# Two operands moved from SBUF to PSUM, and a loop of VectorE written out, in a two-layer graph network kernel

## What was changed

The output of ScalarE's relu in layer 0's node steps (`act_t`) and the row of column numbers with which layer 1's one-hot tiles are built (`iota1`) are put into PSUM banks 5 and 3. Bank 3 no longer takes windows of layer 1: the odd steps of a body share bank 1, and TensorE waits there for the adds of the windows of two steps before, not four. VectorE's 20-body loop over layer 1's node half is written out; those of the other engines stay loops.

```diff
-        act_t, res_t, sq = [nodes[:, i * DM:(i + 1) * DM] for i in range(4, 7)]
+        res_t, sq = [nodes[:, i * DM:(i + 1) * DM] for i in range(5, 7)]
...
-        iota1_sb = sb("iota1_sb", [P, P])
...
         ps_in = bank[5]
+        act_t = bank[5]
...
-        ps_win = [b[:, 0:S * W1N].rearrange("p (s m) -> p s m", s=S) for b in (bank[0], bank[1], bank[3], bank[4])]
-        iota1 = iota1_sb[:, :]
+        ps_win = [b[:, 0:S * W1N].rearrange("p (s m) -> p s m", s=S) for b in (bank[0], bank[1], bank[4], bank[1])]
+        iota1 = bank[3][:, 0:P]
...
# VectorE
             for it in range(NODES1_FROM, NODES1_FROM + NODES1_HEAD):
                 body1(it)
-            with dve.Fori(NODES1_FROM + NODES1_HEAD, BODIES - 1) as it:
+            for it in range(NODES1_FROM + NODES1_HEAD, BODIES - 1):
                 body1(it)
...
# TensorE, step1(g, u, it, reuse)
                 if reuse:
-                    pe.wait_ge(s_add1, (g - U + 1) * S)
+                    pe.wait_ge(s_add1, (g - (1 if u % 2 else U - 1)) * S)
...
             for g in range(U):
-                step1(g, g, 0, False)
+                step1(g, g, 0, g == U - 1)
```

## What the kernel has to compute

```python
# layer 0
xn = (x - mean) * rsqrt(var + 1e-5) * gamma + beta            # statistics over all nodes
feat = concatenate([xn[dst], xn[src] - xn[dst]], axis=-1)
msg = relu(feat @ W1 + b1) @ W2 + b2                          # 128 hidden, 64 out
x = layernorm(x + relu(segment_max(msg, dst)))
# layer 1
agg = segment_sum(x[src], dst)
x = layernorm(x + relu(x @ U.T + agg @ V.T))
```

## Baseline

| | |
|---|---|
| time, median of three runs | 1634.37 us (1633.8 to 1634.51) |
| profiled execution, time and span | 1634.07 us, 1631.2 us |
| busy share of the span | TensorE 71%, VectorE 80%, ScalarE 49%, GpSimd 72% |
| 650 to 1000 us (layer 0, node half): residual adds L891, mean | 34, 658 ns |
| 1100 to 1300 us (layer 1 before its node half): granted clock, VectorE busy | 0.50, about 53% |
| 1400 to 1550 us (layer 1, node half): groups of U and V products | 26 |
| the same stretch: mean of the one-hot build L1114 | about 695 ns |
| starts of centring on the chain of waits, 14 node steps apart | 1411.64, 1493.51 us |
| a gather's issue in the timeline at 1486.24 us, and the gap before it | 0.94 us, 0.30 us |
| window products of two steps in the timeline at 1485.06 us | 1.15 us |

### Its profile

How to read it: one execution, slowest core, us unless ns; L and a number is a source line. 1 busy time by engine, 2 the same in 40 slices (tenths; PEclk the granted TensorE clock), 3 DMA queues, 4 the chain that set the end, 5 groups by cost and what they waited for, 6 DMA issues and landing times. The chain is left out here.

```text
span 1631.2 us, 41236 instructions
## 1 busy us (share of the span) xinstructions
PE 1154.4 (71%) x9856; PEld 668.4 (41%) x9856; DVE 1303.5 (80%) x2907; ACT 793.0 (49%) x2510; POOL 1176.7 (72%) x1191
## 2 busy tenths in 40 slices
PE   0687777777878888888888888633444447777776
PEld 0343333333334444444444444423333335555554
DVE  7899888988887899999999999845555557878787
ACT  4664454444444566666666666422222224444443
POOL 7757777777777777777777777177777777777760
PEclk9999899999999999999999999955555559999999
DMA  9321122222222233333434333311111113444442
GB/s 376 99 76 49 46 52 53 51 52 52 52 52 50 69 91 100 100 102 102 103 102 101 99 102 102 85 43 25 24 25 24 25 31 105 116 115 115 115 111 84
DMA packets 157759, 133.52 MB, mean 82 GB/s; under 512 B 29792, under 2 KB 130592, under 8 KB 156928
## 3 DMA queue, kind: packets, MB, share of 16 engines
q1 hardware_dynamic: 118016, 92.43, 18.3%
q0 software_dynamic: 37632, 38.61, 11.9%
q10 hardware_dynamic: 2048, 1.81, 0.4%
HBM read 106.64 MB, written 26.09 MB: 81 GB/s over the span
## 5 line engine op out<-in xcount | busy, mean ns | idle before, releaser
L482 POOL DMA_INDIRECT xx<-in_x,idx x740 | 734.3, 992 | 237.2 <-issue 213.0
L510 POOL DMA_INDIRECT xx<-y_dram,src_packed x392 | 398.4, 1016 | 159.6 <-issue 93.9
L749 DVE TENSOR_TENSOR agg<-agg,bank 128x65 f32 (+1 forms) x1568 | 338.5, 216 | 212.1 <-PE bank L1221 84.3
L558 ACT ACTIVATE xx<-xx,first 128x64 f32<-128x64 f32 x740 | 196.8, 337 | 318.0 <-DMA xx<-in_x,idx 318.0
L781 DVE TENSOR_TENSOR_SCAN xsxd<-masks,xsxd,bank 64x512 f32<-64x512 bf16 x195 | 250.7, 1286 | 52.8 <-PE bank L1183 47.4
L692 ACT COPY xsxd<-xx 128x64 f32 x784 | 133.9, 241 | 296.7 <-POOLq L516 186.3
L808 DVE TENSOR_TENSOR_SCAN runmax<-masks,runmax,bank 64x512 f32<-64x512 bf16 x195 | 247.8, 1271 | 22.6 <-PE bank L1207 20.3
L1200 PE MATMUL bank<-xsxd,wh 128*128 128x512 f32 x392 | 229.4, 668 | 0.5 <-DVE cols L868 0.4
L1207 PE MATMUL bank<-hid,w 128*64 128x512 f32 x392 | 214.9, 631 | 16.6 <-ACT mrow L576 16.6
L1221 PEld LDWEIGHTS bank<-onehot,mrow 128*64 128x64 f32 x3136 | 118.3, 139 | 201.0 <-DVE agg L749 168.0
L1183 PE MATMUL bank<-ident,xx 128*128 128x128 f32 x740 | 122.9, 290 | 103.7 <-ACT xx L558 101.0
(11 more groups left out here) (148 smaller groups left out, 1263.0 us busy)
## 6 DMA issues: line engine op xcount, KB each, us to landing
masks<-mask_dram SPq DMA_DIRECT2D x392, 64.0 KB
nodes<-in_x_pairs SPq DMA_DIRECT2D x49, 256.0 KB
y_dram<-nodes SPq DMA_DIRECT2D x49, 256.0 KB, 2.4
nodes<-y_dram SPq DMA_DIRECT2D x49, 256.0 KB
out<-nodes SPq DMA_DIRECT2D x49, 256.0 KB
xx<-in_x,idx POOLq DMA_INDIRECT x740
agg<-in_x_pairs SPq DMA_DIRECT2D x5, 2048.0 KB, 23.7
xx<-y_dram,src_packed POOLq DMA_INDIRECT x392
```

Source lines behind the costliest of these rows:

```text
L482: pool.indirect_dma_start(out=rows0(g, g % U)[:, s, 0:C], out_offset=None, in_=x, in_offset=bass.IndirectOffsetOnAxis(ap=idx[:, col:col + ...
L510: pool.indirect_dma_start(out=xx_all[:, at:at + C], out_offset=None, in_=y_rows, in_offset=bass.IndirectOffsetOnAxis(ap=idx1[:, 4 * g + s: ...
L558: last = act.activation(rows[:, s, C:2 * C], rows[:, s, 0:C], ACT.Copy, scale=first[:, bass.ds(g * S + s, 1)])
L749: dve.tensor_tensor(w, w, ps[:, s, :], ALU.add).then_inc(added, 1)
```

## Measured

Run time went up by 0.95%.

The kernel takes 1650.18 us (median of three runs, 1648.88 to 1650.4) where it took 1634.37; the ratio is 1.0095, with a 95% interval from 1.0073 to 1.0118. It is slower by about 16 us.

What follows compares the result with a forecast made beforehand. GpSimd's gathers were taken to bound the first layer's node half and the second layer before its node half, there TensorE and VectorE; 1634.4 - 13 - 19 + 22 = 1624 us, predicted as 1625, range 1604 to 1643.

Steps and rivals of the forecast that it cites:

- The gains: GpSimd's gather issues, no longer stretched: 13 us saved in the first layer, 19 in the second before its node half.
- The ring: Second layer's node half: shared-bank wait chains sum, adds, window product, centring, U,V products and next sum; 6.33 us a step.
- VectorE's gap at the loop's end: Second layer's node half: writing the loop out removes this gap, about 0.5 us a body.
- The sum: Whole kernel: 1634.4 - 13 - 19 + 22 = 1624 us.
- the last term: Second layer's node half: 6.33 us a node step, 0.48 more; over 46 steps 22 us given back.
- The strongest way to slower: Node half: 6.9 us a step from dearer handovers or sagging clock, costing 48 us, 1650 us; any slowing over 0.2%: 0.26.

## Afterwards

### Why the prediction was right in its parts and wrong in its sum

The main cause of the 16 us is the wait of TensorE's odd steps for their shared PSUM bank, in the node half of the second layer. One node step, from one residual sum to the next, went from 5.79 to 6.78 us; over 48 of them that is a loss of 47 us, which outweighs 31 gained. With the same wait on the even steps, and all else of the change kept, the kernel took 1576.15 us, 3.7% less than before the change.

**The gains were right.** The prediction said that GpSimd bounds the first layer's node half and the second layer ahead of its node half, and that its gathers are held up while VectorE reads two operands from SBUF. With one of them in PSUM the mean issue fell from 984 to 944 ns and from 1041 to 943. Every issue of more than 1.0 us in these stretches of the kernel before, 32 and 37 of them, overlapped a VectorE instruction with two operands in SBUF; after the change the longest issue takes 0.96 us. The prediction counted 13 and 19 us; the traces show 12.4 and 19. VectorE's times hardly moved: the one-hot build has a median of 684 or 685 ns for 692 or 693, the residual add 654 for 658. The page "SBUF — State Buffer" of the Trainium skill says in its section "Who interferes with whom" that a VectorE instruction with two SBUF inputs contends with a GpSimd instruction that reads SBUF. The trace agrees, with 1041 ns against 943.

**The ring was right, and its size at full clock.** The prediction said that the odd window products now wait for adds that follow the residual sum, and stand ahead of the products that the next sum needs. So sum, adds, window products, centring, U and V products and the next sum follow one another round a ring, through VectorE and TensorE. The prediction put it at 6.33 us, and the trace has 6.28. Times 48 steps, against 5.79, that is 23.5 us; 22 were counted. That VectorE's gap at the loop's end would not help inside the ring held too: with VectorE's loop put back, and the rest of the change kept, the time was 1650.62 us. The size of that gap, about 0.5 us a body, was too small: with the wait on the even steps, where no ring binds, writing the loop out brought 25 us over 20 bodies, more than 1 us each. The sum did not use it.

**The step that failed is the last term: "That is 6.33 us, 0.48 more; over 46 steps 22 us are given back."** It took every step at TensorE's full clock, and so the sum came to 1624 us and the likeliest time to 1625. After the change, 15 of 48 steps take about 7.94 us, 1.66 more than the ring, together 25 us; the first and the last step are shorter, and all 48 took 47.3 us more than before, where the ring at full clock accounts for 23.5. In each of the 15 the granted clock falls from its high level of 2.4 GHz (1.00) to the low one of 1.2 GHz (0.50), in a stretch in which TensorE had been idle once in every step, up to 2.1 us, waiting for adds. With these waits partly filled by products whose results are not used, the clock was 1.00 in place of 0.92 from 1400 to 1550 us, one long step was left, and the time was 1625.56 us, close to what the prediction had summed. So the term should have been 47 us. The page "TensorE: Matmul & The Clock Gate" of the Trainium skill tells in its section "A second HAM failure mode: psum-queue depth-cycling" of a kernel whose clock goes back and forth because TensorE is idle for short times, often, between groups of products. The trace agrees: 15 falls in 48 steps. Why the clock falls in these steps and not in the others stays open.

**The strongest way to slower, as it was written, is nearly what happened:** a ring of 6.9 us because handovers are dearer or the clock sags, 1650 us. The measured node step is 6.78 us in the mean, through the clock alone, at 1650.18 us. It was priced as a rival and left out of the sum. The trace of before gave a hint and hid the price: TensorE waited for the residual sum in 43 node steps, up to 1.7 us each, and the clock did fall, three times. These falls cost nothing, since VectorE set the pace and the steps took their usual 5.57 us. In the ring TensorE's products are on the path, so each fall costs 1.66 us, and there are 15.

### What to carry to other kernels

When a buffer is shared for want of room, choose the user whose wait lies outside the ring of dependences. Follow the ring link by link through every engine's program order: with the wait on the even steps TensorE waits too, 0.8 us in each node step, and the kernel pays nothing for it. A gain is only worth what the stage's pace lets through: writing out VectorE's loop brought about 25 us where VectorE set the pace, and none where the ring did. And where a change puts TensorE's products and a wait of TensorE on the same ring, reckon with its lower clock as well as with the wait: here the clock alone cost 22 to 27 us.

### What the runs showed of the hardware that was not expected

More work on TensorE made the kernel faster: four unneeded 128x128 products in each node step, 1.06 us a step, put into TensorE's wait, took 22 to 27 us off the changed kernel, since the granted clock stayed at 1.00 from 1400 to 1550 us, where it had been 0.92. The lower bound is from the node steps of the two traces, the upper from the ratios of the times to the kernel before.

ScalarE's relu of 128x512 has a median of 675 ns into PSUM and 710 ns into SBUF.
